# Softmax halves by pairs of heads, blend and output product in two steps each, and new step orders in an eight-core two-layer transformer kernel

## The chip, the cores and the metric

One Trainium2 chip, eight cores, each computing half of one of four sequences. The cores exchange nothing. The metric is the device time of the slowest core in microseconds; smaller is better.

## What is computed

The reference adds to `x` (4 x 512 x 128, f32) a normalised attention layer (16 heads of 8, causal), and then a normalised stack of six blocks. The stack takes nearly all of the work:

```python
for i in range(DEPTH):                                   # DEPTH = 6, DIM = 128, HEADS = 16, DIM_HEAD = 64
    x = attn_layer(shift_tokens(x), Wqkv[i], q_scale[i], k_scale[i], Wo[i]) + x
    x = ffn_layer(shift_tokens(x), ln_g[i], ln_b[i], W1[i], b1[i], W2[i], b2[i]) + x

# attn_layer: q, k, v = x @ Wqkv; q, k = l2norm(.) * scale, rotated; windows of 32 queries see 64 keys
sim = einsum('bhwie,bhwje->bhwij', bq, bk2) * 8.0; sim = where(mask, -max, sim)
out = einsum('bhwij,bhwje->bhwie', softmax(sim, -1), bv2) @ Wo
# ffn_layer: layer norm, then a * gelu(gate) @ W2 + b2, with 341 hidden channels
```

## The kernel before

Each core holds 384 tokens of its own as three tiles of 128. A **unit** is one tile in one of the six blocks, so there are 18 units, u = 0 to 17, with layer u // 3 and tile u % 3. Unit u needs the new `xs` of unit u - 3 (the same tile, one block earlier), so at most three units are under way at once.

A front part computes the first attention layer (until about 98 us in the profile). After it every engine walks its own hand-written list: `TENSOR_STEPS`, `VECTOR_STEPS`, `SCALAR_STEPS`, `GPSIMD_STEPS`, `SYNC_STEPS` (L80 to L105). An entry (kind, n, lag) stands for step `kind` number n of unit i - lag in pass i; `unrolled` (L122) runs all entries in order for i = 0, 1, 2 and so on. An engine never leaves its order: an instruction that waits holds up all behind it. Between the engines only semaphores order the work; each kind has a `Signal` whose `at(u, n)` is the count reached when that step is done.

What the steps of a unit do, in the order in which the data flow:

- `project` 0 to 3 (TensorE, L1124; 0 and 1 give the keys, 2 and 3 the queries): four f32 products of 128x128 each, seen as eight in the profile. `sine`, `cosine` (VectorE, L810), `square` (ScalarE, L613), `swap` (SyncE, two DMAs, L444) and `add` (GpSimd, L540) rotate them and take squares. `value` 0 and 1 (L1131), copied by `vcopy` (L621), shifted by the DMAs of `shift` (L468, L471).
- `sums`, `nevac`, `nturn`, `floor`, `nroot` (a square root with its own table load, L630), `recip`, `newton` 0 to 2 (VectorE, L828, L831, L837), `split` 0 to 3 (L785 ff.), `nback` (TensorE, L1149), `nrows`, `spread` (L1156), `keyed` (L852): inverse norms of queries and keys; the keys are multiplied by theirs.
- `score` (L1170, L1177): mask and products of 64 rows by 32 columns, into `ps_s`, two banks of `ps`, one for the even and one for the odd heads. Then per half n: `max` (L855), `lower` (L860), `scale` (GpSimd, L547), `exp` (ScalarE, L637), `psum` (L864), `inverse` (L867), `pnorm` (GpSimd, L551), `flip` (a 32x32 transpose on VectorE, L873). Half n is the even or the odd heads.
- `blend` (L1192): 128 f32 products (96 for tile 0) of 32x64 by 32x32, seen as 256. Heads 2c and 2c + 1 are pair c. `zcopy` (ScalarE, L641) copies the result, `out` (L1200) multiplies by `Wo`: 8 f32 products of 128x128, one for each pair, seen as 16. `x1` (L881, L883) adds `xs`.
- `mean` (L1205), `center`, `xsq`, `var` (L1209), `veps` (L901), `power` (GpSimd, L556), `rows` (L1213), `gain` (L905), `bias` (L654): the layer norm. `hid` (L1220), `gelu` (L659, own table load), `gated` (L909), `down` (L1226), `new` (L895), which writes `xs` for the unit three later.

`blend` needs both `flip`s; it, `score` and `spread` share PSUM banks, as do `blend`, `hid` and `down`; `wait_bank` makes each wait for the readers of the one before. `project` and `value` alternate between two banks. `IDLE` and `IDLE_ENDS` put products whose result is not used (L934) ahead of given steps.

Of the kernel before, what the change touches and what calls it, by code (L numbers as in the profile page):

```python
# [36 lines left out]
PAIRS = HEADS // 2  # L37
FFN = 341
# [30 lines left out]
class Sequencer:  # L69
# [11 lines left out]
    ("blend", 0, 3), ("project", 2, 1), ("nback", 0, 2), ("out", 0, 3), ("spread", 0, 2), ("mean", 0, 3),  # L81
    ("project", 0, 1), ("var", 0, 3), ("project", 1, 1), ("rows", 0, 3), ("score", 0, 2), ("hid", 0, 3),
    ("value", 1, 1), ("down", 0, 3), ("sums", 0, 1), ("value", 0, 1), ("nturn", 0, 1), ("project", 3, 0),
]
VECTOR_STEPS = [
    ("sine", 2, 1), ("keyed", 0, 2), ("veps", 0, 3), ("sine", 0, 1), ("cosine", 0, 1), ("gain", 0, 3),
    ("sine", 1, 1), ("max", 1, 2), ("lower", 1, 2), ("max", 0, 2), ("gated", 1, 3), ("lower", 0, 2), ("gated", 0, 3),
    ("gated", 2, 3), ("cosine", 1, 1), ("psum", 1, 2), ("inverse", 1, 2), ("psum", 0, 2), ("inverse", 0, 2),
    ("new", 0, 3), ("flip", 1, 2), ("flip", 0, 2), ("floor", 0, 1), ("recip", 0, 1), ("newton", 0, 1),
    ("newton", 1, 1), ("newton", 2, 1), ("split", 0, 1), ("split", 1, 1), ("sine", 3, 0), ("split", 2, 1),  # L90
    ("split", 3, 1), ("cosine", 3, 0), ("cosine", 2, 0), ("x1", 0, 2),
]
SCALAR_STEPS = [
    ("zcopy", 0, 2), ("nrows", 0, 1), ("square", 3, 0), ("xsq", 0, 2), ("center", 0, 2), ("square", 2, 0),
    ("bias", 0, 2), ("square", 0, 0), ("gelu", 1, 2), ("gelu", 0, 2), ("gelu", 2, 2), ("exp", 1, 1),
    ("square", 1, 0), ("exp", 0, 1), ("vcopy", 1, 0), ("nevac", 0, 0), ("nroot", 0, 0), ("vcopy", 0, 0),
]
GPSIMD_STEPS = [
    ("scale", 0, 2), ("pnorm", 1, 2), ("pnorm", 0, 2), ("add", 1, 1), ("add", 0, 1), ("add", 2, 1), ("power", 0, 2),
    ("add", 3, 0), ("scale", 1, 1),  # L100
]
SYNC_STEPS = [
    ("weights", 2, 2), ("weights", 1, 0), ("swap", 1, 1), ("weights", 0, 1), ("swap", 3, 0), ("swap", 2, 0),
    ("weights", 3, 0), ("swap", 0, 0), ("shift", 0, 1),
# [4 lines left out]
    ("down", 0): ("f", 3),  # L109
}  # L110
IDLE_ENDS = {
# [36 lines left out]
def sandwich_kernel(nc, x, wqr, bqr, wkv, bkv, wkr, bkr, wv, bv, wo, bo, w_qk, w_v, w_o, qk_scale, w1, w2, ffn_vec,  # L148
                    c_ident, c_rope, c_causal, c_band, c_sel, c_sel_rows, c_rot, c_rows, out):
    ctx = ExitStack()  # L150
    with ctx:
# [44 lines left out]
        prob = sb("prob", [P, 2, 2, PAIRS, 2 * WIN])  # L196
        top = sb("top", [P, 2, 2, PAIRS])
        sinv = sb("sinv", [P, 2, 2, PAIRS])
# [11 lines left out]
        pt = arena[:, 10240:12288].rearrange("p (s e c a n) -> p s e c a n", s=2, e=2, c=PAIRS, a=2)  # L210
# [46 lines left out]
        ps_blend = ps[:, 2:6, 0:PAIRS * WIN]  # L257
        ps_n = ps[:, 6, :]
# [134 lines left out]
        def _(sync):  # L393
# [44 lines left out]
            def step(kind, n, u):  # L438
# [25 lines left out]
                elif kind == "shift":  # L464

                    sp.wait_ge(val_copied.sem, val_copied.all(u, range(2)))
                    sp.wait_ge(blended.sem, blended.at(u - 2))
# [13 lines left out]
        def _(gpsimd):  # L481
# [868 lines left out]
```

## Time and profile before

| what | us |
|---|---|
| median of 3 runs | 604.38 (598.72 to 606.68) |
| the profiled execution, device time | 601.0 |
| its span on the slowest core (6) | 599.3 |
| spans of the eight cores | 587.9 to 599.3 |
| TensorE / VectorE / ScalarE / GpSimd busy on core 6 | 468.3 / 356.9 / 237.6 / 194.1 |

All rows come from core 6. "Busy" of TensorE is the time in which some matmul is in flight. A gap marked "issue" is one in which an engine waited for nothing that the profile shows. "PEclk" is the clock that TensorE was granted, as a share of 2.4 GHz; it is either 1.0 or 0.5 at any time, so a mean tells how long it was at either. f32 products appear twice, each time with a weight load (PEld).

### The profile page before, as it was taken

How to read it: one execution, taken by the hardware profiler on the slowest of the kernel's cores; microseconds unless marked ns; L12 is line 12 of the kernel's file. 1: busy time of each engine (PE TensorE's matmuls, PEld its weight loads, DVE VectorE, ACT ScalarE, POOL GpSimd, SP SyncE). 2: the span in 40 equal slices, each digit the busy share in tenths (PEclk: the TensorE clock that was granted, in tenths of full speed). 3: DMA queues.
4: the chain of work that ended last, by engine and by line, in shares of the span. 5: the costliest groups of instructions: out<-in, count | busy, mean ns of one | idle time of the engine just before them, and what ended most of it. 6: DMA issues, size and time to landing. Idle time of an engine off the chain costs nothing.

```text
span 599.3 us, 21182 instructions; the slowest of 8 cores (587.9 to 599.3 us)
## 1 busy us (share of the span) xinstructions
PE 468.3 (78%) x9357; PEld 379.2 (63%) x9357; DVE 356.9 (60%) x812; ACT 237.6 (40%) x450; POOL 194.1 (32%) x227
## 2 busy tenths in 40 slices
PE   4989869788688787868879877787788878877672
PEld 2653357576667676666758667676676857757672
DVE  4787536757476764747675584756756566653403
ACT  2435613335254442525253452525435254342311
POOL 6003220536142433414351342614235142332301
PEclk9999998879888887978798897988979798787976
DMA  5800003314323240503134122433223222021000
GB/s 135 232 1 2 2 1 123 117 55 136 109 77 99 73 136 21 164 30 124 67 98 126 70 81 82 128 107 98 81 79 113 69 83 81 23 86 38 2 2 14
DMA packets 32343, 47.41 MB, mean 79 GB/s; under 512 B 4974, under 2 KB 15244, under 8 KB 32252
## 3 DMA queue, kind: packets, MB, share of 16 engines
q1 hardware_dynamic: 32252, 46.06, 25.1%
q8 instruction: 74, 1.21, 0.9%
q14 instruction: 17, 0.14, 0.1%
HBM read 18.32 MB, written 0.20 MB: 31 GB/s over the span
## 4 chain that ended last, share of the span: by engine, by line
PE 46%; DVE 19%; ACT 16%; issue 13%; POOL 3%; DMA 1%; SPq 1%; ACTq 0%; DVEq 0%; POOLq 0%
PE ps L1200 9%; PE ps L1124 9%; PE ps L1192 8%; PE ps L1220 5%; ACT L659 4%; ACT L637 4%; PE ps L1177 4%; DVE arena L873 3%; DVE sinv L864 2%; ACT gate L659 2%; DVE a_nmax L741 2%; ACT prob L637 2%; DVE arena L810 2%; PE ps L968 2%; DVE xs L895 1%
## 5 line engine op out<-in xcount | busy, mean ns | idle before, releaser
L810 DVE TENSOR_TENSOR arena<-ps,rot_l 128x512 f32<-128x512 f32 (+1 forms) x144 | 91.0, 647 | 39.3 <-PE ps L1124 32.4
L1124 PE MATMUL ps<-xs,w_qk_sb 128*128 128x128 f32 (+1 forms) x576 | 92.9, 312 | 7.5 <-ACT arena L613 4.2
L1124 PEld LDWEIGHTS ps<-xs,w_qk_sb 128*128 128x128 f32 x576 | 82.2, 220 | 17.6 <-DVE xs L895 5.5
L556 POOL TENSOR_TENSOR v_rstd<-v_sum,minus_half 128x1 f32<-128x1 f32 x18 | 11.8, 654 | 179.3 <-DVE v_sum L901 179.3
L1192 PE MATMUL ps<-arena,val_late 32*64 32x32 f32 x2112 | 48.6, 231 | 24.2 <-issue 18.7
L547 POOL TENSOR_TENSOR prob<-prob,rnorm 128x512 f32<-128x512 f32 x36 | 37.8, 1049 | 88.9 <-DVE prob L860 88.9
L1192 PE MATMUL ps<-arena,val 32*64 32x32 f32 x2112 | 50.1, 232 | 18.8 <-issue 18.8
L1192 PEld LDWEIGHTS ps<-arena,val_late 32*64 32x64 f32 x2112 | 44.7, 138 | 26.7 <-issue 26.3
L1200 PE MATMUL ps<-arena,w_o_sb 128*128 128x128 f32 (+1 forms) x288 | 61.0, 397 | 0.5 <-issue 0.3
L1200 PEld LDWEIGHTS ps<-arena,w_o_sb 128*128 128x128 f32 x288 | 57.9, 307 | 2.0 <-ACT arena L641 1.0
L934 PEld LDWEIGHTS ps<-ident 128*128 128x128 f32 x374 | 50.7, 204 | 11.7 <-issue 11.0
L1192 PEld LDWEIGHTS ps<-arena,val 32*64 32x64 f32 x2112 | 44.9, 141 | 20.7 <-issue 20.7
L934 PE MATMUL ps<-ident 128*128 128x128 f32 x374 | 54.5, 290 | 0.1
L540 POOL TENSOR_TENSOR k_hat<-arena 128x512 f32<-128x512 f32 (+1 forms) x36 | 42.2, 1194 | 25.0 <-DMA arena<-arena 25.0
L613 ACT ACTIVATE arena<-ps 128x512 f32<-128x512 f32 (+1 forms) x72 | 40.3, 559 | 24.4 <-DVE arena L810 24.4
L540 POOL TENSOR_TENSOR q_hat<-arena 128x512 f32<-128x512 f32 (+1 forms) x36 | 43.1, 1198 | 8.9 <-DMA arena<-arena 8.9
L1131 PE MATMUL ps<-w_v_sb,xs 128*128 128x512 f32 x72 | 44.2, 699 | 1.5 <-issue 1.2
L551 POOL TENSOR_TENSOR prob<-prob,sinv 128x512 f32<-128x512 f32 x36 | 36.9, 1044 | 23.9 <-DVE sinv L867 23.9
L641 ACT ACTIVATE arena<-ps 128x1024 f32<-128x1024 f32 (+1 forms) x18 | 17.2, 953 | 61.7 <-PE ps L1192 61.7
L881 DVE TENSOR_TENSOR x1s<-ps,xs 64x128 f32<-64x128 f32 (+1 forms) x18 | 4.9, 272 | 58.4 <-PE ps L1200 58.4
L659 ACT ACT_TABLE_LOAD x18 | 23.1, 1283 | 41.3 <-PE ps L1220 41.3
L630 ACT ACT_TABLE_LOAD x18 | 23.1, 1283 | 37.7 <-DVE n_x L818 37.7
(146 smaller groups left out, 815.4 us busy)
## 6 DMA issues: line engine op xcount, KB each, us to landing
arena<-arena SPq DMA_DIRECT2D x144, 128.0 KB, 2.5
val_late<-val SPq DMA_DIRECT2D x18, 384.0 KB, 3.9
w_qk_sb<-in_dram SPq DMA_DIRECT2D x24, 256.0 KB
w_v_sb<-in_dram SPq DMA_DIRECT2D x12, 256.0 KB, 4.4
w_o_sb<-in_dram SPq DMA_DIRECT2D x12, 256.0 KB, 3.7
w_sb<-in_dram SPq DMA_DIRECT2D x6, 341.0 KB
val_late<-val SPq DMA_DIRECT2D x12, 128.0 KB, 4.3
rot<-in_dram SPq DMA_DIRECT2D x1, 768.0 KB, 10.7
```

The costliest lines, as they stand in the source:

```text
L540: nc.gpsimd.tensor_tensor(dst, t12[:, n, 0, :].rearrange("p (c n) -> p c n", n=P)[:, :, lo:], t2[:, n, :].rearrange("p (c n) -> p c n", n= ...
L547: nc.gpsimd.tensor_tensor(probs, probs, each_head(by), ALU.mult).then_inc(scaled.sem, 1)
L551: nc.gpsimd.tensor_tensor(probs, probs, each_head(sinv[:, u % 2, n, :]), ALU.mult).then_inc(p_normed.sem, 1)
L613: nc.scalar.activation(sq[:, n, :].rearrange("p (c n) -> p c n", n=P)[:, :, first_key(u):], made, ACT.Square).then_inc(squared.sem, 1)
L637: nc.scalar.activation(prob[:, u % 2, n, :, :], prob[:, u % 2, n, :, :], ACT.Exp).then_inc(exped.sem, 1)
L659: nc.scalar.activation(gate[0:rows, n, lo:], ps_z[0][0:rows, P * n + lo:P * (n + 1)], ACT.Gelu, bias=vec[0:rows, layer, 5 + n:6 + n]).then ...
L810: nc.vector.tensor_tensor(t12[:, n, part, :].rearrange("p (c n) -> p c n", n=P)[:, :, key:], ps_r[use_of("r", ("project", n, u))[0] % 2].r ...
L934: nc.tensor.matmul(bank[:, 0:P], ident[:, :], ident[:, :], start=True, stop=True)
L1124: ins = nc.tensor.matmul(ps_r[at % 2][:, P * j + key:P * (j + 1)], w_qk_sb[:, layer % 2, 4 * n + j, :], xs[:, WIN + P * tile + key:WIN + P ...
L1131: nc.tensor.matmul(ps_r[at % 2], xs[:, WIN + P * tile:WIN + P * (tile + 1)], w_v_sb[:, layer % 2, 512 * n:512 * (n + 1)], start=True, stop ...
L1192: ins = nc.tensor.matmul(ps_blend[HD * e:HD * (e + 1), w, WIN * c:WIN * (c + 1)], values[rows, u % 2, head:head + HD], pt[rows, u % 2, e, ...
L1200: ins = nc.tensor.matmul(ps_out[:, lo:], w_o_sb[:, layer % 2, c, :], z[:, u % 2, c, lo:], start=(c == 0), stop=(c == PAIRS - 1))
```

## The change

The two softmax halves are no longer even and odd heads but the pairs 0 to 3 and 4 to 7. `prob`, `top`, `sinv` and `pt` get an index for the half, and `max` and `lower` read four pairs from each of the two banks. `blend`, `zcopy` and `out` become two steps each, one for each half: `blend` 0 needs `flip` 0 alone, `out` 0 and `out` 1 add up in the same bank, and `x1` waits for `out` 1. All five step lists are new, and the idle products stand in other places. The front part and the arithmetic stay.

In the new lists `down` comes after `value` 0 and `sums` of the unit two later, all four `project`s of a unit stand in one pass, and between `project` 1 and `score` TensorE runs `blend` 0, `project` 2, `out` 0, `blend` 1, `project` 0, `nback`, `out` 1, `spread`, `mean`, `project` 3, `var`, `rows`. The diff, cut to the changed lines:

```diff
--- before.py
+++ after.py
@@ -35,6 +35,7 @@
+HALF = PAIRS // 2
...
@@ -78,42 +79,45 @@
-    ("blend", 0, 3), ("project", 2, 1), ("nback", 0, 2), ("out", 0, 3), ("spread", 0, 2), ("mean", 0, 3),
-    ("project", 0, 1), ("var", 0, 3), ("project", 1, 1), ("rows", 0, 3), ("score", 0, 2), ("hid", 0, 3),
-    ("value", 1, 1), ("down", 0, 3), ("sums", 0, 1), ("value", 0, 1), ("nturn", 0, 1), ("project", 3, 0),
+    ("value", 1, 1), ("nturn", 0, 1), ("project", 1, 0), ("blend", 0, 2), ("project", 2, 0), ("out", 0, 2),
+    ("blend", 1, 2), ("project", 0, 0), ("nback", 0, 1), ("out", 1, 2), ("spread", 0, 1), ("mean", 0, 2),
+    ("project", 3, 0), ("var", 0, 2), ("rows", 0, 2), ("score", 0, 1), ("hid", 0, 2), ("value", 0, 0),
+    ("sums", 0, 0), ("down", 0, 2),
...
-    ("sine", 2, 1), ("keyed", 0, 2), ("veps", 0, 3), ("sine", 0, 1), ("cosine", 0, 1), ("gain", 0, 3),
-    ("sine", 1, 1), ("max", 1, 2), ("lower", 1, 2), ("max", 0, 2), ("gated", 1, 3), ("lower", 0, 2), ("gated", 0, 3),
-    ("gated", 2, 3), ("cosine", 1, 1), ("psum", 1, 2), ("inverse", 1, 2), ("psum", 0, 2), ("inverse", 0, 2),
-    ("new", 0, 3), ("flip", 1, 2), ("flip", 0, 2), ("floor", 0, 1), ("recip", 0, 1), ("newton", 0, 1),
-    ("newton", 1, 1), ("newton", 2, 1), ("split", 0, 1), ("split", 1, 1), ("sine", 3, 0), ("split", 2, 1),
-    ("split", 3, 1), ("cosine", 3, 0), ("cosine", 2, 0), ("x1", 0, 2),
+    ("newton", 1, 2), ("newton", 2, 2), ("split", 0, 2), ("split", 1, 2), ("split", 2, 2), ("split", 3, 2),
+    ("cosine", 2, 1), ("sine", 2, 1), ("x1", 0, 3), ("sine", 0, 1), ("keyed", 0, 2), ("veps", 0, 3),
+    ("cosine", 0, 1), ("sine", 3, 1), ("gain", 0, 3), ("cosine", 3, 1), ("max", 0, 2), ("lower", 0, 2),
+    ("max", 1, 2), ("gated", 1, 3), ("gated", 0, 3), ("gated", 2, 3), ("lower", 1, 2), ("psum", 0, 2),
+    ("inverse", 0, 2), ("new", 0, 3), ("floor", 0, 1), ("flip", 0, 2), ("psum", 1, 2), ("inverse", 1, 2),
+    ("recip", 0, 1), ("cosine", 1, 0), ("flip", 1, 2), ("sine", 1, 0), ("newton", 0, 1),
...
-    ("zcopy", 0, 2), ("nrows", 0, 1), ("square", 3, 0), ("xsq", 0, 2), ("center", 0, 2), ("square", 2, 0),
-    ("bias", 0, 2), ("square", 0, 0), ("gelu", 1, 2), ("gelu", 0, 2), ("gelu", 2, 2), ("exp", 1, 1),
-    ("square", 1, 0), ("exp", 0, 1), ("vcopy", 1, 0), ("nevac", 0, 0), ("nroot", 0, 0), ("vcopy", 0, 0),
+    ("exp", 1, 2), ("nroot", 0, 1), ("vcopy", 1, 1), ("zcopy", 0, 2), ("square", 1, 0), ("zcopy", 1, 2),
+    ("nrows", 0, 1), ("square", 2, 0), ("center", 0, 2), ("xsq", 0, 2), ("square", 0, 0), ("bias", 0, 2),
+    ("square", 3, 0), ("gelu", 1, 2), ("gelu", 0, 2), ("gelu", 2, 2), ("exp", 0, 1), ("vcopy", 0, 0),
+    ("nevac", 0, 0),
...
-    ("scale", 0, 2), ("pnorm", 1, 2), ("pnorm", 0, 2), ("add", 1, 1), ("add", 0, 1), ("add", 2, 1), ("power", 0, 2),
-    ("add", 3, 0), ("scale", 1, 1),
+    ("add", 3, 1), ("power", 0, 2), ("add", 1, 0), ("scale", 0, 1), ("scale", 1, 1), ("pnorm", 0, 1),
+    ("pnorm", 1, 1), ("add", 0, 0), ("add", 2, 0),
...
-    ("weights", 2, 2), ("weights", 1, 0), ("swap", 1, 1), ("weights", 0, 1), ("swap", 3, 0), ("swap", 2, 0),
-    ("weights", 3, 0), ("swap", 0, 0), ("shift", 0, 1),
+    ("swap", 3, 1), ("weights", 0, 1), ("weights", 3, 1), ("shift", 0, 1), ("weights", 1, 0), ("weights", 2, 0),
+    ("swap", 1, 0), ("swap", 0, 0), ("swap", 2, 0),
...
-    ("down", 0): ("f", 3),
+    ("project", 1): ("f", 1), ("rows", 0): ("n", 3),
...
-    ("blend", 0, 16): ("f", 3), ("blend", 0, 17): ("f", 12), ("nback", 0, 0): ("f", 2), ("out", 0, 16): ("f", 2),
-    ("out", 0, 17): ("f", 4), ("mean", 0, 17): ("n", 2), ("project", 0, 0): ("f", 4), ("var", 0, 16): ("n", 2),
-    ("var", 0, 17): ("n", 2), ("rows", 0, 16): ("n", 3), ("rows", 0, 17): ("n", 3), ("hid", 0, 17): ("n", 3),
-    ("value", 1, 0): ("f", 3), ("down", 0, 0): ("f", 4), ("down", 0, 1): ("f", 4), ("down", 0, 16): ("f", 7),
-    ("down", 0, 17): ("f", 5), ("sums", 0, 1): ("f", 10),
+    ("project", 1, 16): ("f", 2), ("project", 1, 17): ("f", 2), ("blend", 0, 0): ("f", 3),
+    ("blend", 0, 16): ("f", 6), ("blend", 0, 17): ("f", 10), ("out", 0, 16): ("f", 2), ("out", 0, 17): ("f", 2),
+    ("project", 0, 0): ("f", 4), ("project", 0, 1): ("f", 2), ("out", 1, 17): ("n", 2), ("mean", 0, 17): ("n", 2),
+    ("var", 0, 16): ("n", 2), ("var", 0, 17): ("n", 2), ("rows", 0, 0): ("n", 3), ("rows", 0, 1): ("n", 3),
+    ("rows", 0, 16): ("n", 3), ("rows", 0, 17): ("n", 3), ("hid", 0, 17): ("n", 3), ("value", 0, 0): ("f", 3),
+    ("down", 0, 16): ("f", 5), ("down", 0, 17): ("f", 5),
...
@@ -193,9 +197,9 @@
-        prob = sb("prob", [P, 2, 2, PAIRS, 2 * WIN])
-        top = sb("top", [P, 2, 2, PAIRS])
-        sinv = sb("sinv", [P, 2, 2, PAIRS])
+        prob = sb("prob", [P, 2, 2, 2, HALF, 2 * WIN])
+        top = sb("top", [P, 2, 2, 2, HALF])
+        sinv = sb("sinv", [P, 2, 2, 2, HALF])
...
@@ -207,7 +211,7 @@
-        pt = arena[:, 10240:12288].rearrange("p (s e c a n) -> p s e c a n", s=2, e=2, c=PAIRS, a=2)
+        pt = arena[:, 10240:12288].rearrange("p (s h e c a n) -> p s h e c a n", s=2, h=2, e=2, c=HALF, a=2)
...
@@ -255,6 +259,7 @@
+        ps_scores = ps_s.rearrange("p e (h c n) -> p h e c n", h=2, c=HALF)
...
@@ -464,7 +469,7 @@
                 elif kind == "shift":
...
-                    sp.wait_ge(blended.sem, blended.at(u - 2))
+                    sp.wait_ge(blended.sem, blended.all(u - 2, range(2)))
...
@@ -521,10 +526,10 @@
-                probs = prob[:, u % 2, n % 2, :, :]
+                probs = prob[:, u % 2, n % 2, :, :, :]
...
-                    return a.unsqueeze(2).to_broadcast([P, PAIRS, 2 * WIN])
+                    return a.unsqueeze(3).to_broadcast([P, 2, HALF, 2 * WIN])
...
                 if kind == "add":
...
@@ -543,12 +548,12 @@
-                    by = rnorm[:, u % 2, HEADS:2 * HEADS].rearrange("p (c e) -> p e c", e=2)[:, n, :]
+                    by = rnorm[:, u % 2, HEADS:2 * HEADS].rearrange("p (h c e) -> p h e c", h=2, e=2)[:, n, :, :]
...
                 elif kind == "pnorm":
...
-                    nc.gpsimd.tensor_tensor(probs, probs, each_head(sinv[:, u % 2, n, :]), ALU.mult).then_inc(p_normed.sem, 1)
+                    nc.gpsimd.tensor_tensor(probs, probs, each_head(sinv[:, u % 2, n, :, :]), ALU.mult).then_inc(p_normed.sem, 1)
                 elif kind == "power":
...
@@ -614,7 +619,7 @@
                 elif kind == "vcopy":
...
-                    act.wait_ge(blended.sem, blended.at(u - 2))
+                    act.wait_ge(blended.sem, blended.all(u - 2, range(2)))
...
@@ -634,12 +639,13 @@
                 elif kind == "exp":
...
-                    nc.scalar.activation(prob[:, u % 2, n, :, :], prob[:, u % 2, n, :, :], ACT.Exp).then_inc(exped.sem, 1)
+                    nc.scalar.activation(prob[:, u % 2, n, :, :, :], prob[:, u % 2, n, :, :, :], ACT.Exp).then_inc(exped.sem, 1)
                 elif kind == "zcopy":
-                    act.wait_ge(attended.sem, attended.at(u - 2))
-                    act.wait_ge(blended.sem, blended.at(u))
-                    nc.scalar.activation(z[:, u % 2, :, lo:].rearrange("p c (w n) -> p w c n", n=WIN),
-                                         ps_blend[:, lo // WIN:, :].rearrange("p w (c n) -> p w c n", n=WIN), ACT.Copy).then_inc(z_copied.sem, 1)
+                    act.wait_ge(attended.sem, attended.at(u - 2, n))
+                    act.wait_ge(blended.sem, blended.at(u, n))
+                    half = slice(HALF * n, HALF * (n + 1))
+                    nc.scalar.activation(z[:, u % 2, half, lo:].rearrange("p c (w n) -> p w c n", n=WIN),
+                                         ps_blend[:, lo // WIN:, :].rearrange("p w (c n) -> p w c n", n=WIN)[:, :, half, :], ACT.Copy).then_inc(z_copied.sem, 1)
                 elif kind == "center":
...
@@ -798,7 +804,7 @@
-                probs = prob[:, u % 2, n % 2, :, :]
+                probs = prob[:, u % 2, n % 2, :, :, :]
...
@@ -852,31 +858,30 @@
                 elif kind == "max":
...
-                    nc.vector.tensor_reduce(top[:, u % 2, n, :], ps_s[:, n, :].rearrange("p (c n) -> p c n", n=2 * WIN), AX.X, ALU.max).then_inc(top_found.sem, 1)
+                    nc.vector.tensor_reduce(top[:, u % 2, n, :, :], ps_scores[:, n, :, :, :], AX.X, ALU.max).then_inc(top_found.sem, 1)
                 elif kind == "lower":
...
-                    nc.vector.tensor_tensor(probs, ps_s[:, n, :].rearrange("p (c n) -> p c n", n=2 * WIN),
-                                            top[:, u % 2, n, :].unsqueeze(2).to_broadcast([P, PAIRS, 2 * WIN]), ALU.subtract).then_inc(lower.sem, 1)
+                    nc.vector.tensor_tensor(probs, ps_scores[:, n, :, :, :], top[:, u % 2, n, :, :].unsqueeze(3).to_broadcast([P, 2, HALF, 2 * WIN]), ALU.subtract).then_inc(lower.sem, 1)
                 elif kind == "psum":
...
-                    nc.vector.tensor_reduce(sinv[:, u % 2, n, :], probs, AX.X, ALU.add).then_inc(p_summed.sem, 1)
+                    nc.vector.tensor_reduce(sinv[:, u % 2, n, :, :], probs, AX.X, ALU.add).then_inc(p_summed.sem, 1)
                 elif kind == "inverse":
...
-                    nc.vector.reciprocal(sinv[:, u % 2, n, :], sinv[:, u % 2, n, :]).then_inc(p_inverse.sem, 1)
+                    nc.vector.reciprocal(sinv[:, u % 2, n, :, :], sinv[:, u % 2, n, :, :]).then_inc(p_inverse.sem, 1)
                 elif kind == "flip":
...
-                    dve.wait_ge(blended.sem, blended.at(u - 2))
+                    dve.wait_ge(blended.sem, blended.at(u - 2, n))
...
-                    nc.vector.transpose(pt[:, u % 2, n, :, :, :].rearrange("p c a n -> p (c a n)"), probs.rearrange("p c n -> p (c n)")).then_inc(flipped.sem, 1)
+                    nc.vector.transpose(pt[:, u % 2, n, :, :, :, :].rearrange("p e c a n -> p (e c a n)"), probs.rearrange("p e c n -> p (e c n)")).then_inc(flipped.sem, 1)
                 elif kind == "x1":
...
-                    dve.wait_ge(attended.sem, attended.at(u))
+                    dve.wait_ge(attended.sem, attended.at(u, 1))
...
@@ -1084,13 +1089,13 @@
                 elif kind == "score":
...
                 elif kind == "blend":
-                    pe.wait_ge(z_copied.sem, z_copied.at(u))
+                    pe.wait_ge(z_copied.sem, z_copied.at(u, n))
                 elif kind == "hid":
...
                 elif kind == "down":
...
                 elif kind == "out":
-                    pe.wait_ge(x1_made.sem, x1_made.at(u))
+                    pe.wait_ge(x1_made.sem, x1_made.at(u) if n else 0)
                 elif kind == "mean":
...
@@ -1183,20 +1188,20 @@
-                    pe.wait_ge(flipped.sem, flipped.all(u, range(2)))
-                    for c in range(PAIRS):
+                    pe.wait_ge(flipped.sem, flipped.at(u, n))
+                    for c in range(HALF):
...
-                                    rows, head = slice(WIN * w, WIN * (w + 1)), HD * (2 * c + e)
-                                    ins = nc.tensor.matmul(ps_blend[HD * e:HD * (e + 1), w, WIN * c:WIN * (c + 1)], values[rows, u % 2, head:head + HD],
-                                                           pt[rows, u % 2, e, c, a, :], start=(a == 0), stop=(a == 1), skip_group_check=True)
+                                    rows, at, head = slice(WIN * w, WIN * (w + 1)), WIN * (HALF * n + c), HD * (2 * (HALF * n + c) + e)
+                                    ins = nc.tensor.matmul(ps_blend[HD * e:HD * (e + 1), w, at:at + WIN], values[rows, u % 2, head:head + HD],
+                                                           pt[rows, u % 2, n, e, c, a, :], start=(a == 0), stop=(a == 1), skip_group_check=True)
...
                 elif kind == "out":
-                    pe.wait_ge(z_copied.sem, z_copied.at(u))
+                    pe.wait_ge(z_copied.sem, z_copied.at(u, n))
...
-                    for c in range(PAIRS):
+                    for c in range(HALF * n, HALF * (n + 1)):
...
                 elif kind == "mean":
```

## Rows read from the trace of the kernel before

**Rows 1.** The summary's first line, and the slowest core: span and mean granted clock.
```profile
PE 468.3 (78%) x9357; PEld 379.2 (63%) x9357; DVE 356.9 (60%) x812; ACT 237.6 (40%) x450; POOL 194.1 (32%) x227
...
core 6: 599.3 us, clock 0.887
```

**Rows 2.** Chain of waits, one pass: start us, length us, engine, written tile, line.
```profile
300.94 1.28 ACT L659
...
302.24 0.80 ACT gate L659 x3
...
303.05 1.28 ACT L637
...
307.52 1.32 DVE arena L873 x2
...
308.97 2.20 PE ps L1192 x132
...
313.26 1.06 PE ps L1192 x49
...
316.38 3.53 PE ps L1200 x16
...
320.33 0.31 DVE x1s L883
...
325.17 1.54 PE ps L1220 x12
```

**Rows 3.** Busy us of the engines (x instructions) in four stretches, with PEclk.
```profile
300.87:326.71 25.84, 21.30 (x515) 18.41 (x514) 15.62 (x38) 11.05 (x21) 9.34 (x9) 0.87 0.31 90
313.20:320.00 6.80, 6.74 (x79) 6.60 (x79) 1.23 (x4) 1.68 (x3) 0.00 (x0) 0.50 0.12 41
415.40:421.50 6.10, 5.14 (x146) 4.54 (x145) 2.60 (x7) 1.76 (x3) 0.00 (x0) 1.00 0.13 46
308.97:314.32 5.35, 3.26 (x257) 3.13 (x257) 3.09 (x11) 2.00 (x3) 2.76 (x3) 0.89 0.02 5
```

**Rows 4.** Timeline of TensorE near 415: start, length, line [idle before <- releaser].
```profile
415.60 0.18 PE L1192 MATMUL ps<-arena,val_late 32*64 32x32 f32 x1 [1.00 <-issue]
...
416.89 1.16 PE L1124 MATMUL ps<-xs,w_qk_sb 128*128 128x128 f32 x8
```

**Rows 5.** Who waited for whom: total us, times, longest us.
```profile
PE ps L1192 <- issue: 37.5, 18, 2.9
...
PE ps L1226 <- DVE gate L909: 24.7, 16, 1.8
```

**Rows 6.** Instruction packets (packets, MB, share), and two gaps in TensorE's timeline.
```profile
q8 instruction: 74, 1.21, 0.9%
...
313.26 0.31 PE L1192 MATMUL ps<-arena,val_late 32*64 32x32 f32 x2 [2.09 <-issue]
...
338.87 0.27 PE L1192 MATMUL ps<-arena,val_late 32*64 32x32 f32 x6 [1.87 <-issue]
```

**Rows 7.** Groups by line and shape: count | busy us, mean ns | idle before.
```profile
L641 ACT ACTIVATE arena<-ps 128x1024 f32<-128x1024 f32 x12 | 12.3, 1024 | 46.0 <-PE ps L1192 46.0
...
L621 ACT ACTIVATE val<-ps 128x512 f32<-128x512 f32 x36 | 21.0, 584 | 0.1
...
L551 POOL TENSOR_TENSOR prob<-prob,sinv 128x512 f32<-128x512 f32 x36 | 36.9, 1044 | 23.9 <-DVE sinv L867 23.9
...
L864 DVE TENSOR_REDUCE sinv<-prob 128x8 f32<-128x512 f32 x36 | 24.6, 685 | 9.4 <-ACT prob L637 8.5
```

**Rows 8.** `newton` 1 twice, an add, and `nback`, in their engines' timelines.
```profile
414.49 0.19 DVE L831 SCALAR_TENSOR_TENSOR n_sq<-n_sq,n_x 128x32 f32<-128x32 f32 x1
...
203.82 1.20 DVE L831 SCALAR_TENSOR_TENSOR n_sq<-n_sq,n_x 128x32 f32<-128x32 f32 x1
...
204.91 1.27 POOL L540 TENSOR_TENSOR q_hat<-arena 128x512 f32<-128x512 f32 x1
...
207.69 0.27 PE L1149 MATMUL ps<-ident_bf,rk_pad 128*128 128x128 bf16 x1 [3.21 <-DVE rk_pad L795]
```

## The prediction

> **What bounds the kernel now.** I read the summary first: TensorE has matmuls in flight for 78% of the span, no other engine for more than 60%, and the slowest core's mean granted clock is 0.887 [rows 1]. At two levels (1.2 and 2.4 GHz) that is 0.113 x 2 x 599.3 = 135 us at the lower one. Then the chain of waits over one pass (one turn of the step tables), from the end of one `hid` to the end of the next, 300.87 to 326.71 = 25.84 us [rows 2, 3]. It has four links:
>
> (a) `hid` end to `blend` start, 8.10 us: table load, gelus, second table load, exponentials, sums, `pnorm`, and both transposes in one go, at whose end `blend` starts.
> (b) `blend`, 308.97 to 314.32 = 5.35 us. In its middle stands a gap of 2.09 us in which nothing released TensorE ("issue").
> (c) its copy beside one `project`, then `out`, then `x1`: 314.32 to 320.64 = 6.32 us. `out` took 3.53 us for 16 products, because the granted clock was 0.50 in 313.2 to 320.0. After a gap of only 1.0 us in the pass near 415 the clock stayed at 1.00 and a `project` took 1.16 us [rows 3, 4].
> (d) `mean` to `hid` end, 6.07 us.
>
> The engine views say why (b) has a gap. TensorE waited 37.5 us for "issue" in 18 `blend`s, once for each, up to 2.9 us [rows 5]. Instruction code arrives in 74 packets of 1.21 MB in all, so 16 KB each, and the gaps repeat by position: counting TensorE's weight loads from the first `project`, the gap at 313.26 is at load 206 of 256 of its `blend` and the one at 338.87 at load 198 of 256, 253 to 255 pairs of load and matmul after the previous likely point [rows 6]. Where such a point falls among slow 128x128 products (a `project`, about 0.14 us a product) the next code is there in time; among the small products of `blend` and `score` (257 in 3.26 us, 13 ns apart [rows 3]) it is not. The Trainium skill (Runtime: NRT & Kernel Launch, Instruction fetch mechanics) says the cost of crossing a 16 KiB boundary is mostly hidden. The trace disagrees for dense small products: 2.09 us here.
>
> **A pass of before, undisturbed.** Without the gap (-2.09) and with (c) at full clock (`out` 3.53 to 1.75, `project` 1.95 to 1.1, in all -2.7) it is 8.1 + 3.0 + 4.0 + 6.07 = 21.1 us. (Half of 3.53 is 1.77; the copy of 1.02 us lies beside the `project` of 1.16 [rows 4, 7].)
>
> **The same pass in the new orders**, from the same `hid` end = 0.
> - Softmax: gelu 2.2, table 1.28, `exp` 0.6: 4.1. `psum` 0.69 and `inverse` 0.2: 5.05. `new` 0.65 on VectorE beside `pnorm` 1.05 on GpSimd: 6.15. `flip` 0 at 0.69: 6.9. `project` 1 of the next unit needs `new` (5.7) and ends at 6.85, so `blend` 0 starts at 7.0, 1.1 earlier than now [rows 2, 7]. The second half has `exp` behind `vcopy` and `nevac` (5.5), then `psum`, `inverse`, `pnorm` and `flip` 1: 9.7, in time for `blend` 1.
> - TensorE in order: `blend` 0 1.5, `project` 2 1.1, `out` 0 0.9, `blend` 1 1.5, `project` 0 1.1, `nback` 0.3, `out` 1 0.9, `x1` 0.75: 8.05 us, against 3.0 + 4.0 = 7.0 now. The halves don't save here: each copy is hidden under a `project`, as the whole copy almost is now, and one `project` more stands in front of the last `out`. Cost +1.05. ScalarE's two half copies are two of 0.58 by the 128x512 copy, against one of 1.02 [rows 7]; the 0.15 more lies in ScalarE's idle time.
> - `mean` to `hid`: `mean` 0.45, `project` 3 1.1, `var` 0.3, `veps` 0.2, `power` 0.65, `rows` 0.3, `score` 1.7, `hid` 1.55 and hand-overs: 6.45 against 6.07. Now a `project` covers `power`; in the new order only three idle products do. +0.38.
>
> Undisturbed: 7.0 + 8.05 + 6.45 = 21.5, that is +0.4 per pass. With an end wait or two I take +0.5: **+9 us** in 18. The bounds are 0 (hand-overs hidden) and +18 (twice as many).
>
> The moved waits (`shift` and `vcopy` on both blends, `flip` on its own half) are for units two passes back. In the queue of SyncE the swaps of a unit now come behind `shift` and two weight loads, but the `add`s they feed run a pass later: free. The layouts of `prob`, `top`, `sinv`, `pt` keep 512 elements per instruction: free, while a view over two PSUM banks could cost nothing or a tenth of the 0.69 us. Fill and drain run the same steps: 0.
>
> **Code gaps.** Per full pass there are 513 load/matmul pairs against 511, so the gaps of the list above keep their positions in the stream. Mapped to the new order, 14 of 18 still fall inside a blend (the two named at 64 and 54 of 128 of `blend` 1, on the path), and 4 among `out` 0, `project` 2 or the first ten loads of `blend` 1, where slow products cover them. -4 x 2.1 = **-8 us** (bounds 0 and -38).
>
> **Lower clock.** The gap in the middle of blending is followed by half speed in all but two or three passes; before it stands an idle wait for `flip`. In the new order `project` 2 and `out` 0 stand right ahead. I take half speed after 9 gaps rather than 16, at 2.2 us each (a little under the 2.7 above): **-15 us** (bounds 0 and -36). TensorE also waits for `gated` ahead of `down`, 24.7 us in 16 times, 1.5 each [rows 5]; `value` and `sums` (2.4 us) now stand there in place of `value` and idle products, and some of these waits were followed by half speed: **-4 us**. That wait itself is inside link (a), whose end the softmax sets.
>
> **Shared access of VectorE and GpSimd.** The `newton` step lasts 0.19 us, but 1.20 when GpSimd adds at the time; in the pass near 204 `nback` came 3.21 us late [rows 8]. The Trainium skill (SBUF — State Buffer, SBUF: two separate sides) calls it an exclusive lock: whoever starts first holds the port pair for its whole instruction. By this rule, the trace agrees. The two late passes go: **-3 us** (bounds +36, the rival below, and -3).
>
> Sum: +9 - 8 - 15 - 4 - 3 = -21. The profiled span of 599.3 gives 578. The median of the runs, 604.4, is 5.1 above that span, so 583; I give **585 us**, own range 565 to 592.
>
> **Rivals.**
> 1. Same. The lower clock follows every gap as before, because the 2 us of nothing decide and not the work ahead. The terms -15 and -4 fall away: 604.4 + 9 - 8 - 3 = 602. For it: the 0.50 right after 2.09 us of gap. Against: after 1.0 us none, so it isn't every gap.
> 2. Slower: `newton` against the adds. Three adds (1.2 us each) now follow `pnorm` 1 back to back, 9.0 to 12.6, and `newton` starts at 10.3, as in the pass near 204 [rows 8]. Two of three steps waiting makes the split end at 13.7, after `project` 0 (13.1), all three at 15.1: `nback`, and `out` 1 queued behind it, are 2.0 us late. Without other gains 602 + 18 x 2.0 = 638. It decides once `nback` starts later than `project` 0 ends. Against it: in 14 passes the code gap in `blend` 1 gives the same 2 us.
> 3. The gaps vanish, as 128 small products between slow ones let the code arrive. -37.5 and most of their half speed (16 x 2.2 = 35): 604.4 + 9 - 38 - 35 - 7 = 534. Against: 128 products still take only 1.5 us. By the page's rule of hidden fetches, too, they would cost nothing and the time would be 534; the row of 2.09 us speaks against it.
>
> **How the numbers follow.** Forecast 0.45, rival 1 0.33, rival 2 0.12, rival 3 0.07, any other slowing 0.03. About 2% can be told from no change here. Faster 0.45 + 0.07 = 0.52; same 0.33; slower 0.15. The range takes the forecast and rival 1 with their bounds: 562 to 613; above lies rival 2, below rival 3.
>
> **What would show it.** Right: `blend` 0 starts about 7 us after `hid` ends; a gap of about 2 us in most `blend` 1s and 14 or so in all; core clock up from 0.887 to about 0.91; period of a pass near 25. Wrong: clock at 0.887 or lower (rival 1), `nback` waiting for `rk_pad` with `n_sq` means near 1 us (rival 2), no gaps in `blend` (rival 3), or `blend` 1 waiting for its `flip`, which my clock of 9.7 against 10.5 excludes by only 0.8 us.

## The result, and the profile after

| | before | after |
|---|---|---|
| median of all runs, us | 605.53 (598.72 to 611.71, 4 runs) | 563.24 (557.29 to 567.37, 4 runs) |
| ratio, 95% interval | | 0.930 (0.916 to 0.944) |
| span of the profiled slowest core | 599.3 (core 6) | 560.2 (core 0) |
| mean over the cores of granted clock; us at half speed | 0.894; 125 | 0.939; 67 |
| gaps in `blend`, mean over the cores: count, us | 17.9, 35.0 | 8.3, 10.4 |
| gaps in `score`, the same | 4.5, 9.0 | 0.8, 1.3 |
| gaps in `project`, the same | 1.0, 1.0 | 3.4, 7.7 |
| all gaps of TensorE marked "issue", us | 47.8 | 24.6 |

The kernel is 7.0% faster: 42 us where I had forecast 19 to 20. The time lies just inside the given range and outside the forecast's own. In some executions the cores of one die show a lower clock and the program takes longer; ratios leave these executions out, medians don't. Us at half speed is worked out as (1 - clock) x 2 x span, from the profiled execution.

The summary's first line, and the slowest core, of the changed kernel, against [rows 1]:
```profile
PE 447.1 (80%) x9372; PEld 354.1 (63%) x9373; DVE 373.0 (67%) x812; ACT 244.8 (44%) x468; POOL 193.7 (35%) x227
...
core 0: 560.2 us, clock 0.936
```
TensorE does as many matmuls in 21 us less of busy time. The waits of TensorE, against [rows 5] (`blend` is now L1197, `score` L1182, `down` L1231, `project` L1129, `nback` L1154):
```profile
PE ps L1231 <- DVE gate L914: 14.8, 16, 1.6
...
PE ps L1197 <- issue: 14.3, 10, 2.7
...
PE ps L1129 <- issue: 7.2, 3, 4.0
...
PE ps L1154 <- DVE rk_pad L801: 5.6, 7, 1.4
```
The gaps in `blend` went from 18 with 37.5 us to 10 with 14.3, the wait ahead of `down` from 24.7 to 14.8. But three gaps now stand in a `project`. All 27 such gaps of the eight cores are among the first six products behind a half blend, as here the longest of core 0, behind three products:
```profile
369.62 1.39 PE L1129 MATMUL ps<-xs,w_qk_sb 128*128 128x96 f32 x5 [4.00 <-issue]
```
So part of what left `blend` went no further than the next step. Over all steps the gaps fell by 23 us a core, to half. Two passes without a gap of 2 us, from one end of `hid` to the next, busy us by engine and the clock, against [rows 3]:
```profile
281.13:304.34 23.21, 19.22 (x518) 15.82 (x518) 17.37 (x39) 11.43 (x22) 10.46 (x10) 1.00 0.42 129
259.30:281.13 21.83, 18.34 (x454) 15.01 (x454) 17.30 (x38) 11.65 (x22) 9.66 (x9) 1.00 0.36 115
```
At full clock all through; of the 23.21 us of the first, 1.26 are a gap in `hid`. The second blends tile 0, which has fewer products. Steps of the first pass on TensorE, in its timeline (start us, length us, line, count; x13 and x16 are the first rows of a half blend):
```profile
288.28 0.32 PE L1197 MATMUL ps<-arena,val_late 32*64 32x32 f32 x13 [0.34 <-DVE arena L878]
...
290.65 1.08 PE L1205 MATMUL ps<-arena,w_o_sb 128*128 128x128 f32 x8
291.67 0.34 PE L1197 MATMUL ps<-arena,val_late 32*64 32x32 f32 x16
...
294.81 0.22 PE L1154 MATMUL ps<-ident_bf,rk_pad 128*128 128x128 bf16 x1 [0.44 <-DVE rk_pad L801]
294.86 1.11 PE L1205 MATMUL ps<-arena,w_o_sb 128*128 128x128 f32 x8
```
From the end of `hid` (281.13) `blend` 0 starts after 7.15 us, `blend` 1 after 10.5, `out` 1 after 13.7. The gaps that are left look as before:
```profile
337.41 0.30 PE L1197 MATMUL ps<-arena,val 32*64 32x32 f32 x2 [2.67 <-issue]
```
Half speed followed this one, as the busy time and clock of the next stretch show:
```profile
338.70:345.50 6.80, 6.80 (x121) 6.50 (x120) 2.47 (x8) 1.34 (x4) 0.33 (x1) 0.50 0.30 97
```
That a gap is a wait for code is what the DMA view of the kernel before points to, cut to 310.5 to 312.5, the gap of [rows 6]: of all DMA queues one packet moved there. In the 2 us around the start of that `blend` (307.5 to 309.5) there was none.
```profile
DMA packets 1, 0.02 MB, mean 8 GB/s; under 512 B 0, under 2 KB 0, under 8 KB 0
...
q8 instruction: 1, 0.02, 4.0%
```
It is so in every case: for each of the 200 "issue" gaps over 0.5 us that the eight cores have in the units of the kernel before, and each of the 106 of the changed one, exactly one packet of 16 KB on the instruction queue ends in the 2 us before the gap does, 1.1 to 1.7 us ahead of its end.

### The profile page after: what moved, and what is told of

It is laid out like the page before. It is cut to its first block, busy times and chain, and to the rows that moved or that the text cites. A ratio compares the mean times of both kernels' runs of the same rounds, so it can differ in the third digit from the quotient of the medians.

```text
span 560.2 us, 21299 instructions; the slowest of 8 cores (544.5 to 560.2 us)
## 1 busy us (share of the span) xinstructions
PE 447.1 (80%) x9372; PEld 354.1 (63%) x9373; DVE 373.0 (67%) x812; ACT 244.8 (44%) x468; POOL 193.7 (35%) x227
## 4 chain that ended last, share of the span: by engine, by line
issue 34%; PE 23%; POOL 17%; ACT 13%; DVE 11%; DMA 1%; POOLq 0%; ACTq 0%; SPq 0%; DVEq 0%
POOL q_hat L545 7%; PE ps L1225 5%; PE ps L1182 4%; ACT L665 4%; POOL prob L556 4%; ACT L642 4%; POOL k_hat L545 3%; DVE sinv L869 2%; DVE a_nmax L747 2%; ACT prob L642 2%; POOL v_rstd L561 2%; PE ps L973 2%; ACT gate L665 1%; PE ps L939 1%; PE ps L1026 1%
## 5 line engine op out<-in xcount | busy, mean ns | idle before, releaser
L1129 PE MATMUL ps<-xs,w_qk_sb 128*128 128x128 f32 (+1 forms) x576 | 91.2, 307 | 14.4 <-issue 7.2
L1129 PEld LDWEIGHTS ps<-xs,w_qk_sb 128*128 128x128 f32 x576 | 79.1, 213 | 20.1 <-issue 8.4
L816 DVE TENSOR_TENSOR arena<-ps,rot_l 128x512 f32<-128x512 f32 (+1 forms) x144 | 88.4, 638 | 3.4 <-PE ps L1129 2.9
L618 ACT ACTIVATE arena<-ps 128x512 f32<-128x512 f32 (+1 forms) x72 | 40.8, 567 | 71.3 <-DVE arena L816 69.6
L1197 PE MATMUL ps<-arena,val 32*64 32x32 f32 x2112 | 51.6, 228 | 14.1 <-issue 14.0
L939 PE MATMUL ps<-ident 128*128 128x128 f32 x390 | 58.9, 287 | 0.1
L561 POOL TENSOR_TENSOR v_rstd<-v_sum,minus_half 128x1 f32<-128x1 f32 x18 | 9.9, 549 | 135.1 <-DVE v_sum L906 135.1
L1197 PE MATMUL ps<-arena,val_late 32*64 32x32 f32 x2112 | 49.8, 230 | 7.3 <-DVE arena L878 6.8
L556 POOL TENSOR_TENSOR prob<-prob,sinv 128x512 f32<-128x512 f32 x36 | 37.5, 1042 | 46.2 <-DVE sinv L872 46.2
L1197 PEld LDWEIGHTS ps<-arena,val 32*64 32x64 f32 x2112 | 43.9, 138 | 15.1 <-issue 15.0
L647 ACT ACTIVATE arena<-ps 128x512 f32<-128x512 f32 (+1 forms) x36 | 20.2, 561 | 74.6 <-PE ps L1197 74.6
L1197 PEld LDWEIGHTS ps<-arena,val_late 32*64 32x64 f32 x2112 | 44.1, 137 | 12.9 <-issue 11.1
L1205 PE MATMUL ps<-arena,w_o_sb 128*128 128x128 f32 (+1 forms) x288 | 47.8, 318 | 1.7 <-issue 1.4
L1205 PEld LDWEIGHTS ps<-arena,w_o_sb 128*128 128x128 f32 x288 | 43.2, 229 | 2.8 <-issue 1.6
L1136 PE MATMUL ps<-w_v_sb,xs 128*128 128x512 f32 x72 | 38.4, 615 | 0.6 <-ACT arena L618 0.6
L878 DVE STREAM_TRANSPOSE arena<-prob 128x512 f32<-128x512 f32 x36 | 25.6, 711 | 18.6 <-POOL prob L556 18.6
```

What stands on the lines that cost most here:

```text
L556: nc.gpsimd.tensor_tensor(probs, probs, each_head(sinv[:, u % 2, n, :, :]), ALU.mult).then_inc(p_normed.sem, 1)
L618: nc.scalar.activation(sq[:, n, :].rearrange("p (c n) -> p c n", n=P)[:, :, first_key(u):], made, ACT.Square).then_inc(squared.sem, 1)
L816: nc.vector.tensor_tensor(t12[:, n, part, :].rearrange("p (c n) -> p c n", n=P)[:, :, key:], ps_r[use_of("r", ("project", n, u))[0] % 2].r ...
L939: nc.tensor.matmul(bank[:, 0:P], ident[:, :], ident[:, :], start=True, stop=True)
L1129: ins = nc.tensor.matmul(ps_r[at % 2][:, P * j + key:P * (j + 1)], w_qk_sb[:, layer % 2, 4 * n + j, :], xs[:, WIN + P * tile + key:WIN + P ...
L1136: nc.tensor.matmul(ps_r[at % 2], xs[:, WIN + P * tile:WIN + P * (tile + 1)], w_v_sb[:, layer % 2, 512 * n:512 * (n + 1)], start=True, stop ...
```

## The experiments

Ratios are against the kernel before on the same chip, with 95% intervals. "Gaps" are those in `blend`, "all gaps" every "issue" gap of TensorE, both as means over the cores of one profiled execution.

**Is it the position in the code?** e1, e2 and e12 put idle pairs into the front part, into the kernel before (64) and the changed one (64, 128):
```diff
             fill(FRONT[12], ps[:, 4, :])
+            for _ in range(64):      # 128 in e12
+                nc.tensor.matmul(ps[0:WIN, 4, 0:WIN], ident_bf[:, 0:WIN], ident_bf[:, 0:WIN], start=True, stop=True)
```


> The kernel before, with 64 small bf16 products (one weight load and one matmul each) that nobody reads put on TensorE in the front part, where it waits for the layer norm. They move every later TensorE instruction 64 load/matmul pairs down the instruction stream and change nothing else. Theory A (the code gaps go because halved blends alternate with slow products, wherever the code points fall): the old order has a blend of 256 dense pairs, so a gap stays in nearly every blend: 15 to 19 gaps, some 30 to 37 us, time 595 to 615. Theory B (the change moved the code points away from the blends, by luck of position): the old order shifted by 64 loses or gains a third of its gaps or more, time moves by over 12 us either way.

> The changed kernel with the same 64 idle pairs in the front part. Theory A: 10 or so gaps in the blends with 6 to 16 us in all, time 555 to 572 as without the shift. Theory B: code points that fell on slow products now fall 64 pairs further on, in a blend: 15 or more gaps in the blends, over 28 us, and 580 to 600.

> The changed kernel with 128 idle pairs in the front part, half of the distance at which the gaps repeat, so the code points lie as far as they can from where they lay. Theory A: again 6 to 12 gaps in the blends, under 20 us, 555 to 572. Theory B: 15 or more gaps, over 28 us, 580 or more.

| | us | ratio | gaps: count, us | all gaps, us | us at half speed |
|---|---|---|---|---|---|
| e1, before + 64 | 602.9 | 1.001 (0.998 to 1.005) | 18.1, 35.7 | 46.0 | 121 |
| e2, after + 64 | 561.0 | 0.935 (0.930 to 0.940) | 9.9, 16.3 | 24.5 | 72 |
| e12, after + 128 | 556.9 | 0.929 (0.922 to 0.936) | 6.4, 9.5 | 21.7 | 56 |

Theory A holds three times, theory B falls: at all positions tried, two in the old order and three in the new, the old order has 18 gaps in 18 `blend`s and the new one 6 to 10, with a quarter to a half of the time. Counted over all steps the gaps are 46 to 48 us in the old order and 22 to 25 in the new one, of which 5 to 8 us stand in the `project`s behind the half blends. Among the three positions of the new order the times differ by no more than their intervals allow.

**Is it the split or the new orders?** e3 makes `blend`, copy and `out` whole again in the new orders; e4 puts the split alone into the old ones.
```diff
 # e3, against the changed kernel (one blend, zcopy, out of all eight pairs)
-("project", 1, 0), ("blend", 0, 2), ("project", 2, 0), ("out", 0, 2), ("blend", 1, 2), ("project", 0, 0), ("nback", 0, 1), ("out", 1, 2),
+("project", 1, 0), ("project", 2, 0), ("blend", 0, 2), ("project", 0, 0), ("nback", 0, 1), ("out", 0, 2),
 # e4, against the old orders (halves 0 and 1 changed over in every list)
-("blend", 0, 3), ("project", 2, 1), ("nback", 0, 2), ("out", 0, 3),
+("blend", 0, 3), ("project", 2, 1), ("out", 0, 3), ("blend", 1, 3), ("nback", 0, 2), ("out", 1, 3),
-("zcopy", 0, 2),
+("zcopy", 0, 2), ("zcopy", 1, 2),
```


> The changed kernel with all its new step orders and its layout by pairs of heads, but blend, its copy and the output product whole again: project 1, project 2, blend, project 0, nback, out. Theory A: gaps of 2 us return in nearly every blend (30 us or more) and half speed with them; gain of the new orders alone small, time 585 to 602. Theory C (the new orders give the gain through work ahead of down and an earlier blend; the split gives little): 560 to 572.

> The step orders of the kernel before, with the new layout and with the split alone: blend 0, project 2, out 0, blend 1, nback, out 1 in place of blend, project 2, nback, out; half copies one after the other on ScalarE, half 0 ahead of half 1. Theory A: blend gaps fall from 37 us to 15 or less and half speed with them, time 565 to 585. Theory C: no gain, 595 to 615, since both transposes end before the first blend in this order.

e3 took 640.5 us, 1.064 (1.060 to 1.069), with 15.5 gaps of 36.0 us and 189 us at half speed. e4 took 571.4, 0.943 (0.936 to 0.951), with 3.6 gaps of 2.8 us, 15.8 us of all gaps and 83 us at half speed in the profiled execution of 577.0 us; in the two fastest, 564.2 and 569.9, it was 69 and 71. So the split alone gives 5.7%, and the new orders without it lose. Both of e3's expectations were too low. TensorE's waits in e3 (core 3) name two more losses:
```profile
PE ps L1197 <- issue: 39.9, 16, 4.1
...
PE ps L1129 <- ACT val L626: 19.0, 17, 1.3
...
PE ps L1197 <- DVE arena L878: 17.5, 18, 4.0
```
`project` 2 ahead of `blend` waits for the bank that `vcopy` 1 reads, and `blend` for `flip` 1, which the new orders put 2.7 us behind `flip` 0. The difference of e3 and the changed kernel is thus not the gaps alone. Nor is e4 free of new waits: `project` 2 waits for the bank that `vcopy` reads (13.6 us, 0.4 before) and `out` for its half copies (10.1 us, 0.3 before). Code can arrive in them, so e4's few gaps may owe something to these waits; no run separates the two. Against e4 the changed kernel is 1.4% faster, and the intervals overlap (0.936 to 0.951, 0.916 to 0.944).

**What in the split?** e5 takes the kernel before and moves `project` 2 into the middle of a `blend` that stays whole for all its readers; e6 and e7 put four and two idle products there.
```diff
 # e5; blenda: pairs 0 to 3, no signal; blend: pairs 4 to 7
-("blend", 0, 3), ("project", 2, 1),
+("blenda", 0, 3), ("project", 2, 1), ("blend", 0, 3),
 # e6 (4), e7 (2)
 for c in range(PAIRS):
+    if c == PAIRS // 2:
+        idle_products("f", 4)
```


> The kernel before with one thing moved: project 2, which stood behind blend, now stands in its middle, after pairs 0 to 3. Blend stays one step for everybody else, its copy, out, the layout and all orders are the old ones. Theory A (the dense run of 256 pairs is what opens the gap): gaps in blend fall from 17 to 19 (33 to 37 us) to 8 or fewer (under 12 us), half speed from 104 to 142 us to about 90, time 565 to 582. Theory D (the gain of the split is that copy and output product overlap with blending): no gain here, rather a loss of up to 1 us a pass, since project 2 no longer covers the copy: 600 to 620.

> The kernel before with four f32 products of 128x128 that nobody reads (eight slow load/matmul pairs, about 1.1 us) in the middle of each blend. Theory A: what matters is time without many instructions, so the gap goes in most passes as with a project there: 2 us and the half speed saved against 1.1 us spent, 575 to 592. Theory D: 18 times 1.1 us lost, 615 to 630.

> As the last, with two idle products (four slow pairs, about 0.55 us). Theory A: half of the cover, the gap shrinks or goes in some passes only, 585 to 602. Theory D: 608 to 618.

| | us | ratio | gaps: count, us | gaps in `score`, us | all gaps, us | us at half speed |
|---|---|---|---|---|---|---|
| e5 | 600.3 | 0.999 (0.995 to 1.003) | 9.4, 10.1 | 11.1 | 25.9 | 115 |
| e6 | 595.3 | 0.991 (0.988 to 0.994) | 16.9, 16.6 | 15.3 | 34.1 | 85 |
| e7 | 609.2 | 1.014 (1.008 to 1.020) | 19.8, 24.0 | 13.1 | 40.8 | 122 |

The time in `blend` gaps shrinks as theory A said: 35 us, 24 with two idle products, 17 with four, 10 with a `project`. It isn't in proportion: four idle products are as many and as long as a `project`, and in e6 and e7 there are as many gaps as before, only shorter. Some of the time came back in `score` (9.0 us before). e6 pays for its 18 x 1.1 us and gains 0.9%; its 595 us lie between the ranges of the two theories. e7's 609 us lie in theory D's. e5's time didn't move. Its waits (core 6) show where the gain went:
```profile
PE ps L1201 <- ACT arena L641: 12.8, 14, 1.1
PE ps L1177 <- issue: 12.6, 6, 4.0
PE ps L1192 <- issue: 11.7, 10, 2.2
...
PE ps L1124 <- ACT val L621: 8.2, 10, 1.0
```
`project` 2 no longer covers the whole copy, so `out` (L1201) waits for it, 12.8 us; moved forward, it waits 8.2 us itself for the bank that `vcopy` reads (L621), which may be one reason why e5 has fewer gaps than e6; and `score` has 3 us more of gaps. Half speed fell by 10 us only. Theory D had the time right; theory A expected gaps under 12 us, which came, and the time of 565 to 582, which didn't.

e9 tells whether half copies mend that: e4 with `out` 0 moved behind `blend` 1.
```diff
-("blend", 0, 3), ("project", 2, 1), ("out", 0, 3), ("blend", 1, 3), ("nback", 0, 2), ("out", 1, 3),
+("blend", 0, 3), ("project", 2, 1), ("blend", 1, 3), ("nback", 0, 2), ("out", 0, 3), ("out", 1, 3),
```


> The step orders of before with the split of e4, except that both output products stand behind the second blend: blend 0, project 2, blend 1, nback, out 0, out 1. Against the whole copy with project 2 in the middle (600 us) it has half copies, so the first is hidden under project 2 and only the second (0.6 us) and its wait stand in front of out 1, and out 0 covers that. Theory E (the gain of the split is two things that need each other: fewer code gaps, and copies that stay covered although a project has moved into the blend): 568 to 582, about as e4. Theory F (out 0 between the blends is needed as a second block of slow products): 585 to 600 with over 15 us of gaps in the blends.

578.0 us, 0.962 (0.955 to 0.969), 6.5 gaps of 6.5 us, 21.7 us of all gaps, 100 us at half speed. That lies in theory E's range. From e5 to e9 22 us go. `out` no longer waits for a copy (12.3 us in e5, as a mean over the cores, none here). But two things more changed than copy and output: the first half needs `flip` 0 alone, so the wait for transposes ahead of `blend` fell from 4.6 to 0.5 us, and the halves are pairs of heads. What each gives wasn't measured by itself. `out` 0 between the blends (e4 against e9, 0.943 and 0.962) gives the last 2%, some 11 us.

**What is the early start worth?** e10 makes the first blend of the changed kernel wait for both transposes, with `project` 2 ahead of it (and `square` 1 ahead of the first copy on ScalarE).
```diff
-("project", 1, 0), ("blend", 0, 2), ("project", 2, 0), ("out", 0, 2), ("blend", 1, 2), ("project", 0, 0), ("nback", 0, 1), ("out", 1, 2),
+("project", 1, 0), ("project", 2, 0), ("blend", 0, 2), ("project", 0, 0), ("out", 0, 2), ("blend", 1, 2), ("nback", 0, 1), ("out", 1, 2),
-pe.wait_ge(flipped.sem, flipped.at(u, n))
+pe.wait_ge(flipped.sem, flipped.all(u, range(2)))
```


> The changed kernel with the early start taken away: the first blend waits for both transposes, and project 1, project 2 run before it, project 0 and out 0 between the halves. Theory E (interleaving is the gain, the early start only what the new orders need to pay for themselves): the first blend starts some 3 us after where it did, one project of 1.1 us is moved ahead of it, so 1.0 to 1.6 us a pass are lost, 580 to 595, with half speed between 70 and 120 us. Theory G (the early start is the gain): 610 or more, near the 640 of e3.

619.8 us, 1.031 (1.023 to 1.038); 5.6 gaps of only 7.8 us, but 145 us at half speed. That is theory G's number, and 25 us above theory E's. But the waits that e3 had are here too, in core 4, and a third, of `out` 1 for its half copy, so it isn't the early start alone that is measured:
```profile
PE ps L1129 <- ACT val L626: 19.0, 17, 1.3
...
PE ps L1197 <- DVE arena L878: 17.5, 16, 4.1
...
PE ps L1205 <- ACT arena L647: 9.1, 17, 0.6
```
So few gaps aren't enough: 18 us of all gaps went here with more half speed (145) than the 48 us of the kernel before (125), so other idle time is followed by the lower clock too. In the new orders, whose second half is late, the start before `flip` 1 seems needed, though e10 doesn't measure it alone. In the old ones (e4), where the transposes follow each other at once, it is worth at most one transpose (0.7 us a pass), and the split pays all the same.

**The idle products, and a try at more.** e8 drops the idle products of every pass. e11 puts `project` 0 where TensorE waits for `power`:
```diff
 # e8
-("project", 1): ("f", 1), ("rows", 0): ("n", 3),
 # e11; sine, cosine, square, swap, add of projects 0 and 3 change places
-("blend", 1, 2), ("project", 0, 0), ("nback", 0, 1), ("out", 1, 2), ("spread", 0, 1), ("mean", 0, 2), ("project", 3, 0), ("var", 0, 2), ("rows", 0, 2),
+("blend", 1, 2), ("nback", 0, 1), ("out", 1, 2), ("spread", 0, 1), ("mean", 0, 2), ("project", 3, 0), ("var", 0, 2), ("project", 0, 0), ("rows", 0, 2),
```


> The changed kernel without its idle products of every pass (one ahead of project 1, three ahead of rows); the rest of the idle products stays. If they only fill a wait, the time stays within 1% of 562; if they keep the granted clock up, half speed rises from some 70 us to 100 and the time to 570 to 580.

> A try at a faster version: the changed kernel with project 0 moved from between blend 1 and nback to between var and rows, where three idle products stood and TensorE waited for GpSimd's power; the rotations, squares, swaps and adds of the two last projects change places with it. It saves about 0.9 us of idle products and waiting in each pass and pays about 0.4 us, as the second half copy is no longer covered by a project: 545 to 560. If the copy's wait brings half speed ahead of out 1, or VectorE with two more rotations ahead of max holds up the softmax: 562 to 575.

e8: 561.5, 0.936 (0.930 to 0.941), no change beyond the noise, though half speed rose from 67 to 89 us. Its gaps moved as well: 7.2 us in `blend`, but 6.9 in `score`, 21.3 in all. e11: 579.8, 0.964 (0.957 to 0.972), slower than the changed kernel by 3%, above both of its expectations. Core 4 tells the main reason, a wait that I had named for the change itself:
```profile
PE ps L1154 <- DVE rk_pad L801: 18.6, 14, 2.2
```
With no `project` in front of it `nback` stands there before the norms are split.

## Why the prediction was right or wrong

**Right.** The kernel got faster, and the two causes named, fewer code gaps and less half speed, are the two that moved. Link (a): `blend` 0 at 7.15 us after `hid` for 7.0, `blend` 1 at 10.5 for 10.5. The undisturbed pass took 21.83 us, and 23.21 less its gap of 1.26 is 21.95, for 21.5. (In the pass of before I took 3.0 and 4.0 us for (b) and (c); 5.35 - 2.09 and 6.32 - 2.7 are 3.26 and 3.62. The sum of 21.1 stays.)

**Wrong: the term "code gaps", -8 us.** I mapped the likely points of the old stream into the new order and held that each point inside a half blend is a full gap of 2.1 us (14 of 18, most of them in `blend` 1) and that slow products cover the other 4. Both halves of this failed. In the blends stood 8.3 gaps of 1.3 us each, 10.4 us in place of 35.0, and only a third of the `blend` 1s had one. And slow products right behind a half blend don't cover a point: 3.4 gaps with 7.7 us stand in `project`s and 1.9 with 1.5 us in `out`. `score`, which I had left out, lost another 8 us. That isn't the new orders' doing alone, as e8 and e11, with nearly the same orders, have 6.9 and 6.1 us there. Over all steps the gaps fell from 47.8 to 24.6 us, so the term was -23 and not -8. Mapping points was the wrong tool: e2 and e12 shift them by 64 and 128 pairs, and all gaps stay at 24.5 and 21.7 us. What matters in these runs is how long the dense stretch is and what slow work or waiting stands around it. Rival 3 had that mechanism at full size (no gaps, 534 us); half of the gap time stayed.

**Wrong: the reason of the term "lower clock", -15 - 4, and its size.** Half speed fell by 58 us a core. What is done in 58 us at half speed takes 29 at full, so at most 29 us are saved, against my 19. But I had expected the 15 because `project` 2 and `out` 0 stand ahead of a gap. Counted over the eight cores, 114 of 131 gaps of 1.8 us and more were followed by half speed in the kernel before (the clock fell between the gap's start and 2.5 us after its end), and 44 of 49 in the changed one: the same share. Work ahead of a gap didn't hold the clock; there are fewer long gaps, 6 a core in place of 16. That the term came out large is thus no merit of my reason.

With -23 and at most -29 the remaining +10 is the price of the new orders and hand-overs, for which I had +9. It is a remainder, but TensorE's waits bear it out: 7.0 us more for `power`, 7.0 for `nevac` ahead of `nturn`, 4.7 for `new` ahead of `project` 1, and 10.7 less for `gated` ahead of `down`, means over the cores.

**Rival 1 (same)** fell by its price, since the long gaps went; its mechanism, that the clock follows the 2 us of nothing whatever stands ahead, is what the counts above show. **Rival 2 (slower, `newton` against the adds)** took place but not its price. In the pass of 259 to 281, on VectorE and TensorE:
```profile
269.62 1.19 DVE L834 TENSOR_TENSOR n_sq<-n_inv 128x32 f32<-128x32 f32 x1
270.84 1.19 DVE L837 SCALAR_TENSOR_TENSOR n_sq<-n_sq,n_x 128x32 f32<-128x32 f32 x1
...
273.24 0.22 PE L1154 MATMUL ps<-ident_bf,rk_pad 128*128 128x128 bf16 x1 [0.86 <-DVE rk_pad L801]
```
Two of three steps wait for an add each, as worked out ("the split ends at 13.7"; here at 13.8), and `nback` is 0.86 us late; in all 5.6 us on core 0. As a mean over the cores this wait went from 7.6 to 6.8 us, so my term of -3 should have been about -1. e11 shows the deciding point: without the `project` in front it is 18.6 us on core 4.

**Still open.** The changed kernel and e4 differ by 1.4%, within the noise, so what the new orders give on top of the split isn't settled. Nor is how half speed and lost time trade exactly: e8 had 22 us more of it at the same time. Nor why slow products in the middle of a `blend` shorten its gap by as much as they do: e6's idle products and e5's `project`, equally long, left 17 and 10 us. A split with both halves back to back wasn't tried: ScalarE would be reading a bank of `ps` while TensorE writes the other half into it, which the Trainium skill (PSUM — Partial Sum Buffer, PSUM bank collisions raise a hardware error) rules out; no run here shows it.

## What to carry to other kernels

Look for "issue" gaps of TensorE inside runs of small products and in the first products behind them, and for the instruction packet beside them: 256 load/matmul pairs at 13 ns each outran their code by 2 us, and with 128 pairs between blocks of eight slow products half of the gap time was left. Add up the gaps of all steps, since a change moves them from one step to the next. Break such a run up with work that has few and long instructions, and see what that work used to cover: e5 gained 22 us of gaps and lost them again to a copy and a bank. Look also at what the clock does behind a gap: nine in ten of the gaps of 1.8 us and more were followed by half speed here, in the old orders and in the new ones.

## What the runs showed that I had not expected

Idle products, which cost 1.1 us a pass, paid for themselves by a small margin (e6, 0.991): 14 us of gaps and 41 us of half speed went with them. Whether they helped as cover for the code or by keeping TensorE at work isn't shown. And taking the gaps away didn't by itself bring the clock back: e5 and e10 had 10 and 8 us of gaps in `blend` and still 115 and 145 us at half speed, since waits for a copy, a bank or a transpose had come in their place.
